# Batch statistics from second moments, keys folded into the query weights, and the expert stage without loops

**Trace summary.** The page is one execution under the profiler, slowest core; times in us unless marked ns, Lnnn a source line. Parts: engine busy times, 40 slices in busy tenths (PEclk is TensorE's granted clock), DMA queues, the critical chain, the costliest instruction groups (busy, mean ns, idle before and its releaser), DMA issues. The chain is left out here.

```text
span 2931.1 us, 40008 instructions
## 1 busy us (share of the span) xinstructions
PE 2483.0 (85%) x12832; PEld 1405.1 (48%) x12832; DVE 1890.2 (64%) x5660; ACT 1078.4 (37%) x2153; POOL 1659.6 (57%) x1343
## 2 busy tenths in 40 slices
PE   8997999999999999799947787676777777777777
PEld 6884555555555555377733333333333333333333
DVE  4335777777777776333367767676777677677774
ACT  3221555555555555422233233232332332322322
POOL 1110666666666667400047766766666767666674
PEclk9996999999999999899968888898888988888889
DMA  6644121212112120323169999999999999999997
GB/s 209 191 129 105 35 51 35 51 35 51 42 43 51 35 51 2 130 101 122 65 259 409 409 409 404 390 399 394 396 395 393 397 381 408 388 396 387 395 407 281
DMA packets 205423, 676.20 MB, mean 231 GB/s; under 512 B 25192, under 2 KB 26728, under 8 KB 199976
## 3 DMA queue, kind: packets, MB, share of 16 engines
q0 software_dynamic: 147456, 536.94, 46.6%
q1 hardware_dynamic: 57792, 137.13, 15.2%
HBM read 623.07 MB, written 50.91 MB: 230 GB/s over the span
## 5 line engine op out<-in xcount | busy, mean ns | idle before, releaser
L1313 PE MATMUL ex_acc<-ex_ring,ex_diag 128*128 128x512 f32 x2048 | 1010.1, 653 | 364.6 <-ACT ex_diag L1365 364.6
L1288 POOL DMA_INDIRECT ex_ring<-table,ex_idx x1024 | 982.6, 960 | 446.1 <-issue 315.0
L1488 DVE CUSTOM_DVE_ANT_0 ex_ring<-ex_ring,ex_xn 128x512 f32<-128x512 f32 x1024 | 641.9, 689 | 378.5 <-DMA ex_ring<-table,ex_idx 346.0
L1313 PEld LDWEIGHTS ex_acc<-ex_ring,ex_diag 128*128 128x128 f32 x2048 | 421.8, 211 | 932.9 <-issue 543.3
L571 POOL TENSOR_TENSOR at_pc<-at_pf 128x1024 f32<-128x1024 f32 x256 | 609.3, 2380 | 324.4 <-ACT at_pf L722 324.4
L737 DVE TENSOR_REDUCE at_mpart<-at_m_ps 128x1 f32<-128x512 f32 x978 | 611.4, 683 | 221.9 <-PE at_m_ps L595 217.6
L722 ACT ACTIVATE at_pf<-at_s_ps 128x1024 f32<-128x1024 f32 x512 | 496.3, 1021 | 450.0 <-PE at_s_ps L623 450.0
L1365 ACT ACTIVATE ex_diag<-ex_ident,ex_coef 128x128 f32<-128x128 f32 x1024 | 313.1, 388 | 314.2 <-DVE ex_coef L1507 311.1
L595 PE MATMUL at_m_ps<-at_ka,at_qa 100*128 100x512 f32 x978 | 378.4, 432 | 5.9 <-DVE at_mpart L742 1.5
L623 PE MATMUL at_s_ps<-at_qa,at_ka 102*128 102x512 f32 x1024 | 320.4, 399 | 0.3 <-ACT at_pf L722 0.2
L1360 ACT ACTIVATE ex_th<-ex_arg 128x8 f32<-128x8 f32 x128 | 26.7, 208 | 675.8 <-DVE ex_arg L1496 675.8
(11 more groups left out here) (134 smaller groups left out, 2190.7 us busy)
## 6 DMA issues: line engine op xcount, KB each, us to landing
at_ka<-ka_d SPq DMA_DIRECT2D x96, 256.0 KB
ex_ring<-table,ex_idx POOLq DMA_INDIRECT x1024, 8.2
at_qa<-qa_d SPq DMA_DIRECT2D x96, 128.0 KB
q_d<-mx_qs SPq DMA_DIRECT2D x12, 1024.0 KB, 4.0
ex_qt<-q_d SPq DMA_DIRECT2D x12, 1024.0 KB, 8.7
ao<-ctx_t SPq DMA_DIRECT2D x8, 1024.0 KB, 7.7
ka_d<-pj_hi SPq DMA_DIRECT2D x32, 256.0 KB, 3.0
ka_d<-pj_lo SPq DMA_DIRECT2D x32, 256.0 KB, 3.5
```

The costliest lines, as they stand in the source:

```text
L1288: pool.indirect_dma_start(ring[g % RG][:, k, :], None, table, bass.IndirectOffsetOnAxis(ap=idx[u][:, n:n + 1], axis=0),).then_inc(rows_in[ ...
L1313: last = pe.matmul(acc[u][:], diag[g % 2][k][:], ring[g % RG][:, k, D:EW], start=(g == 0 and k == 0), stop=(g == PH - 1 and k == TOPK - 1))
L1488: chain.mark(vec.tensor_tensor_reduce(down, down, xn[u][:], 1.0, 0.0, ALU.mult, ALU.add, hid[g % 2][:, k:k + 1]))
```

**Timings so far.**

| what | value |
|---|---|
| time, median of 3 runs | 2932.65 us (2931.84 to 2933.07) |
| profiled execution, its own time | 2932.91 us |
| its span in the trace | 2931.1 us |
| start of `mix` (first `mx_at`) | 1199.6 us |
| end of `mix`, first DMA issue of `experts` | about 1474 us |
| busy: PE, DVE, ACT, POOL | 85%, 64%, 37%, 57% |

**Reference program.**

```python
x = x + xattn(layernorm(x), ctx, ...)              # x: 2 x 1024 x 512, ctx: 2 x 2048 x 512
xn = layernorm(x)
q = xn @ w_q                                       # 512 -> 2048 = 2 sides x 8 heads x 128
mean, var = q.mean((0, 1)), q.var((0, 1))          # over all 2048 tokens
q = (q - mean) * rsqrt(var + 1e-5) * bn_gamma + bn_beta
sim = einsum('pbnhd,hkpd->pbnhk', q, keys)         # 128 keys per head and side
sx, ix = top_k(sim[0], 8); sy, iy = top_k(sim[1], 8)
scores, pk = top_k(all 64 sums sx + sy, 8)         # -> 8 expert numbers per head
h = gelu(einsum('bnd,bnhkd->bnhk', xn, down_embed[indices])) * softmax(scores)
out = x + einsum('bnhk,bnhkd->bnd', h, up_embed[indices])
```

**Change tried.**

- `mix` no longer forms queries. It keeps a running second moment `xn^T xn` (upper triangle, 1280 columns for each tile) in four PSUM banks, sums the tokens on GpSimd, and loads `w_q`, its transpose `f_wqt` (a new input) and the keys into the ring's memory, which now exists from `mix` on. It works in 16 tiles with all loops unrolled, and stores only `x2`; the normalization of each token stays in `norm`.
- `experts` starts with setup in two halves of four heads: mean and variance of each query column from `w_q`, its transpose and the second moment; gain and shift; `w_key = w_q * (gain * keys)` in float32, kept in `ao`; and a constant row for the shift.
- `SIM_AT` gives, for the head after whose matmuls a group of similarities stands, the tile ahead, half and side.
- Per tile it normalizes `x2` again on ScalarE, transposes it once, and multiplies it with `w_key`: four groups of four float32 products of 512 columns and one float32r product for the constant, in place of 16 products of 128 columns.
- The first gathers may use ring buffers 0 and 1; buffers 2 and 3 wait for the second half of the setup. `experts` has no loops any more, and tokens are taken in order.

```diff
 # mix, TensorE
-            def query(c, k):
...
-                    for w_part, x_part in ((wq_hi, xh), (wq_hi, xl), (wq_lo, xh)):
-                        last = pe.matmul(qp[k % 4][:], w_part[:, d, k * P:(k + 1) * P].bitcast(F32R),
...
+            def products(t):
                 pe.wait_ge(xn_made, t + 1)
+                for a in range(DC):
+                    last = pe.matmul(cp[a][:, a * P:D], xn[t % NB][:, a * P:(a + 1) * P], xn[t % NB][:, a * P:D],
+                                     start=(t == 0), stop=(t == NT - 1))
+                last.then_inc(cov_done, 1)
...
+            for t in range(NT + 2):
+                if t < NT:
+                    turn_attended(t)
+                if t >= 2:
+                    products(t - 2)
...
+                if t < NT:
+                    output(t)
 # experts, SyncE
-                sp.dma_start(qt[:].rearrange("p c t -> p (c t)"),
-                             q_d[bass.ds(tokens(t), 1), :, :, :].rearrange("o p c t -> (o p) (c t)")).then_inc(q_in, 16)
-                sp.dma_start(xn[u][:], xn_d[bass.ds(tokens(t) * P, P), :]).then_inc(x_in[u], 16)
 # experts, GpSimd
+            shift_keys(0)
+            for t in range(NT):
+                for g in range(PH):
+                    if t == 0 and g == 2:
+                        shift_keys(1)
+                        pool.wait_ge(w_full, 2 * PH)
 # experts, TensorE
+            def squares(half, k):
+                for a in range(DC):
+                    last = pe.matmul(zs[n % 3][:, a * P:D], w_nat[half][:, a, k, :], cov[:, a, a * P:D],
+                                     start=(a == 0), stop=(a == DC - 1))
...
+            def fold_weights(half, side):
...
+                    for k in range(4):
+                        last = pe.matmul(ws[half][n % 4][:, k * P:(k + 1) * P],
+                                         w_turned[half][:, side * 4 + k, a * P:(a + 1) * P],
+                                         keys_gain[:, side * 4 + k, :], start=True, stop=True)
...
-                for k, c in enumerate(HALVES[half]):
-                    pe.wait_ge(qn_made, t * QC + half * HQC + k + 1)
-                    last = pe.matmul(sim[c // 4][:, c % 4, :], qn[:, k, :], keys[:, c, :], start=True, stop=True)
+                pe.matmul(whole, pick_row[row, :].bitcast(F32R), const[row, half, :].bitcast(F32R),
+                          start=True, stop=False)
+                for d in range(DC):
+                    last = pe.matmul(whole, xt[:, d * P:(d + 1) * P], w_key[:, u, d, :],
+                                     start=False, stop=(d == DC - 1))
...
+        SIM_AT = {0: (1, 1, 1), 3: (2, 0, 0), 5: (2, 0, 1), 7: (2, 1, 0)}
+        TURN_AT = 2
 # experts, VectorE
+            for half in range(2):
+                statistics(half, chain)
+                affine(half, chain)
+                keep_weights(half, 0)
...
+                for g in range(half * HH, half * HH + HH):
+                    route_part(0, 0, g, chain)
             slot_weights(0, 0, chain)
+            for t in range(NT):
+                tile(t, t % 2, chain, routes=t + 1 < NT, before=t > 0)
```

More of the change, by code:

```diff
@@ L816, in _, with staging, flat @@
             take_output(NHEAD - 1, chain)
-def kept_queries(ao):
-    return ao[:].rearrange("p n q d -> p (n q d)").rearrange("p (c s t) -> p c s t", c=QC, s=TPC)
-def mix(nc, x, w_proj, w_q, ident_in, ao, rinv, x2_d, xn_d, q_d, mvq):
+def staging(ring_all):
+    def flat(g):
+        return ring_all[:, g, :, :].rearrange("p k e -> p (k e)")
+    HALF = QC // 2
+    W = DC * HALF * P
+    w_nat = [flat(g)[:, 0:W].rearrange("p (a k e) -> p a k e", a=DC, k=HALF) for g in (0, 3)]
+    w_turned = [flat(g)[:, W:2 * W].rearrange("p (k i) -> p k i", k=HALF) for g in (0, 3)]
+    keys = flat(2)[:, 0:2048].rearrange("p (h k n) -> p h k n", h=2, k=HALF)
+    cov = flat(2)[:, 2048:4096].rearrange("p (a j) -> p a j", a=DC)
+    mean_x = flat(2)[:, 4096:4608]
+    keys_gain = flat(2)[:, 4608:5632].rearrange("p (k n) -> p k n", k=HALF)
+    keys_shift = flat(2)[:, 5632:6656].rearrange("p (k n) -> p k n", k=HALF)
+    junk = [flat(2)[:, 6656 + 512 * u:7168 + 512 * u] for u in range(2)]
+    return w_nat, w_turned, keys, cov, mean_x, keys_gain, keys_shift, junk
@@ L832, in mix @@
+def mix(nc, x, w_proj, f_wq, f_wqt, keys_t, ident_in, ao, rinv, ring_all, norm, x2_d):
     with ExitStack() as ctx:
         sb, psum, sem = allocators(nc, ctx, "mx")
-        NCH = B * TQ // CH
-        ident = sb("ident", [P, P])
[L836 to L848, removed]
+        XB, NB = 4, 3
+        w_nat, w_turned, keys, cov, mean_x, _, _, _ = staging(ring_all)
+        spare = ring_all[:, 1, :, :].rearrange("p k e -> p (k e)")
+        wp = spare[:, 0:DC * D].rearrange("p (c e) -> p c e", c=DC)
@@ L849, in mix @@
+        xt = [spare[:, (DC + u) * D:(DC + 1 + u) * D] for u in range(XB)]
+        at = [spare[:, (8 + u) * D:(9 + u) * D] for u in range(2)]
+        att = [spare[:, (10 + u) * D:(11 + u) * D] for u in range(2)]
+        x2 = [spare[:, (12 + u) * D:(13 + u) * D] for u in range(NB)]
+        sums = spare[:, 15 * D:16 * D]
+        xn = [sb(f"xn{u}", [P, D]) for u in range(NB)]
+        ident = sb("ident", [P, P])
+        ones = sb("ones", [P, P])
         st = sb("st", [P, 6])
@@ L874, in mix @@
         xn_made = sem("xn_made")
[L875 to L883, removed]
+        cov_done = sem("cov_done")
+        sums_done = sem("sums_done")
+        mean_full = sem("mean_full")
+        rows_out = [sem(f"rows_out{u}") for u in range(NB)]
+        const_done = sem("const_done")
         passed = sem("passed")
         dve = sem("dve")
[L887 to L913, removed]
         block = ctx.enter_context(nc.Block())
@@ new lines, in stage @@
+            def stage(half):
+                for side in range(2):
+                    first = side * PH + half * 4
+                    here = slice(side * 4, side * 4 + 4)
+                    sp.dma_start(w_nat[half][:, :, here, :].rearrange("p a k e -> p a (k e)"),
+                                 f_wq.rearrange("(a p) e -> p a e", p=P)[:, :, first * P:(first + 4) * P]
+                                 ).then_inc(staged, 16)
+                    sp.dma_start(w_turned[half][:, here, :], f_wqt[:, first:first + 4, :]).then_inc(staged, 16)
+                    sp.dma_start(keys[:, half, here, :], keys_t[:, first:first + 4, :]).then_inc(staged, 16)
@@ new lines, in _ @@
+            sp.dma_start(ident[:], ident_in).then_inc(ident_here, 16)
+            sp.dma_start(wp, w_proj.rearrange("(c p) e -> p c e", p=P)).then_inc(wp_in, 16)
+            for t in range(XB):
+                load_x(t)
+            stage(0)
+            stage(1)
+            for t in range(NT):
+                store_rows(t)
+                if t + XB < NT:
+                    load_x(t + XB)
+            sp.wait_ge(staged, 16 * 12)
+            for u in range(NB):
+                sp.wait_ge(rows_out[u], 16 * len(range(u, NT, NB)))
@@ L965, in _ @@
         @block.gpsimd
         def _(pool):
[L967 to L976, removed]
@@ L1083, in _ @@
-            act.wait_ge(eps_done, 1)
-            chunks(act, front_part, query, prepare)
+            act.wait_ge(const_done, 2)
+            for t in range(NT + 1):
+                if t < NT:
+                    copy_attended(t)
+                if t >= 1:
+                    spread(t - 1)
+            act.wait_ge(cov_done, NT)
+            act.activation(cov[:, 0, P:D], cp[0][:, P:D], ACT.Copy, scale=2.0)
+            for a in (0, 3):
+                act.activation(cov[:, a, a * P:(a + 1) * P], cp[a][:, a * P:(a + 1) * P], ACT.Copy)
@@ L1146, in experts @@
-def experts(nc, table, keys_t, gamma_t, beta_t, ident_in, mvq, x2_d, xn_d, q_d, q_kept, out):
-    def tokens(t):
-        return t + NT - TPC if isinstance(t, int) and t < TPC else t - TPC
+            vec.memset(eps[:], EPS).then_inc(const_done, 1)
+            for t in range(NT):
+                normalize(t)
+            vec.wait_ge(cov_done, NT)
+            for a in (1, 2):
+                vec.tensor_scalar(cov[:, a, (a + 1) * P:D], cp[a][:, (a + 1) * P:D], 2.0, None, ALU.mult)
+                vec.tensor_copy(cov[:, a, a * P:(a + 1) * P], cp[a][:, a * P:(a + 1) * P])
@@ L1161, in experts @@
         ident = sb("ident", [P, P])
-        keys = sb("keys", [P, QC, NKEY])
         gam = sb("gam", [P, QC])
@@ L1165, in experts @@
         eps = sb("eps", [P, 1])
-        qsc = sb("qsc", [P, QC])
-        qbi = sb("qbi", [P, QC])
-        qt = sb("qt", [P, QC, P])
-        qn = sb("qn", [P, HQC, P])
-        xn = [sb(f"xn{u}", [P, D]) for u in range(2)]
-        x2 = [sb(f"x2{u}", [P, D]) for u in range(2)]
+        XB, NB = 4, 3
+        w_nat, w_turned, keys, cov, mean_x, keys_gain, keys_shift, junk = staging(ring_all)
+        w_key = ao[:].rearrange("p n q d -> p (n q d)").rearrange("p (u a n) -> p u a n", u=4, a=DC)
+        square = sb("square", [P, HQC])
+        mean_q = sb("mean_q", [P, HQC])
```

(204 more changed lines are left out.)

393 lines of the change are left out of this document (149 added, 244 removed).

**Estimate beforehand.** It took TensorE to bound the old mix stage and the gathers to bound the expert stream. From 2933 us, mix gains 130, setup loses 60 and the stream gains 55: 2808 us, 2745 to 2880 in 8 of 10 cases.

**Outcome.** The kernel now needs 6.3% less time.

| | before | after |
|---|---|---|
| median | 2932.39 us (4 runs) | 2749.31 us (4 runs, 2747.75 to 2749.90) |
| ratio | | 0.9372, 95% interval 0.9361 to 0.9384 |
| span of the profiled execution | 2931.1 us | 2747.7 us |

The change takes 183 us off. The span of each kernel can be cut at the same five events: the first instruction of `mix`, its last one on VectorE, the first gather, the first output addition (`ex_yo`, tile 0) and the last one (tile 15).

What follows compares the result with a forecast made beforehand.

Steps and rivals of the forecast that it cites:

- The mix stage: Old mix stage of 274 us, bound by TensorE mainly through the query product: new stage takes 140 us, 130 us gained.
- 7 us of TensorE a tile, 113 us in all: New mix stage: TensorE work left for transposes, output products and second-moment products in 16 token tiles.
- with a lower clock at the start and the waits between engines I take 140 us: New mix stage: TensorE's 113 us raised to 140 us for a slower clock at first and waits between engines.
- The setup: Start of the expert stage: variance products, reductions, key folding and longer similarities ahead of the first gather lose 60 us.
- The stream: Expert stage after its start: bound by the gathers, 55 us gained from loads of queries and normalized tokens dropped.
- 43 us: Expert stream: time of the 12.6 MB of queries and 4.2 MB of normalized tokens no longer loaded, at 392 GB/s.
- this allowance: Expert stream: 55 us taken, between 43 us for bytes and 100 us, as added TensorE work can hold ring buffers longer.
- the case that the dips in the DMA rate come with the query loads: Expert stream: if dips below 409 GB/s came with the query loads too, the gain would be 100 us.
- 409 GB/s where nothing disturbs it: Expert stream of the old kernel: DMA rate when undisturbed, against 392 GB/s over 1432 us.
- TensorE as the danger: Expert stream: ring waits for TensorE; at 96 us a tile 1536 us instead of 1432, kernel near 2967 us; slower 0.08.
- 81 us of TensorE a tile: Expert stream: wider similarities add about 14 us a tile, so TensorE's 66 us of 89 become 81 of 86.

**Why the prediction was right in direction and short in size.**

Measured: 2749.3 us, 183 us less than before; predicted were 2808 us, with 2745 to 2880 as the range. The main cause of the gain is the query product that left the `mix` stage, which bound it on TensorE: the stage went from 273.8 to 109.9 us, 164 us less. The expert stage's stream (from the first to the last output addition) gave 87 us; the setup in front of it took 68 us back. The forecast missed by 59 us: 34 in `mix` and 32 in the stream on one side, 8 in the setup on the other. The time lies only 4 us above the lower end of the range, and 45 us of the stream's gain came from two things that the prediction did not have, so that the range held is in part luck.

**The mix stage (predicted: 130 us gained; measured: 164).** The prediction said that TensorE bounds the old stage, which was right, and that 7 us of TensorE a tile, 113 us in all, remain. The new stage took 109.9 us and TensorE was busy for 100.4 of them, at a granted clock of 0.97, so this term was 13 us too large. The step that failed is mainly the one after it, "with a lower clock at the start and the waits between engines I take 140 us": it added 27 us, and TensorE was idle for 9.5. TensorE was busy for 88.3 of the 90 us from 1210 to 1300 us, at a granted clock of 1.00. The order of the new stage, which puts the second-moment products of a tile two tiles back between the transposes and the output product of the present one, is the likely reason; no run tries another order. That TensorE was the bound before is shown by a run: with only one of the three parts of the query product the old kernel took 2844.0 us, 88 us less for 512 matmul records, and the stage shrank from 273.8 to 185.9 us. There the covered waits did come out, and TensorE's busy share fell from 92 to 76%.

The price can be read from the two traces as a difference: TensorE's busy time in the stage fell from 253.0 to 100.4 us, though four small products a tile came in, and its idle time from 20.8 to 9.5 us. Most of that idle time went at the start: from 1210 to 1240 us TensorE was busy for 18 us before and for 28 us after. The means of the records mislead here: those of the query product show 390 to 427 ns each, but they overlap, and 768 of them would be more than the whole stage. The Trainium skill, TensorE: Matmul & The Clock Gate, section Wait — 56ns, not 53.3ns?, gives 215.7 ns from start to start for 512 columns at the full clock; an estimate by it is 166 us for the 768 records. The trace agrees to a few per cent: the query product's records start 0.23 us apart, and with 512 of them gone TensorE's busy time fell by 111.6 us, 0.218 us each. The stage gave back less, 0.17 us each, since waits were laid bare.

**The setup (predicted: 60 us lost; measured: 68).** The variance products, the folding and the first similarities put the first gather 57.2 us behind the end of `mix` instead of 20.7, and the second half of the setup, which stands in front of the first tile's dots on VectorE, adds 32 us to the first tile. In that stretch GpSimd, which issues the gathers, waited 10.3 us for the two ring buffers that held weights and 22.8 us for buffers that only an accumulation could free; before, such waits came to 0.9 us. With only one of the four products of each similarity left in the new kernel the first tile ended 15 us earlier; a part of the loss is therefore float32 similarities that nothing hides.

**The stream (predicted: 55 us gained; measured: 87).** The prediction took the gathers as the bound, and put bytes no longer loaded at 43 us. That held: without the query loads the kernel before took 2900.4 us, 32 us less, and the token loads are worth 10 us more, as the rest of a run in which queries, tokens and the ring's place together took 76.2 us off the stream, of which queries and place had given 32.7 and 33.7 us alone. The other 12 us of the 55 were an allowance between 43 us and the 100 us that it gave for the case that the dips in the DMA rate come with the query loads. They don't: without the loads the rate still fell from 409 to 340 GB/s at places, so this allowance had no ground. And it missed the two other parts altogether.

- *The ring's place, 34 us.* The four ring buffers started 32 bytes past a multiple of 256 in SBUF; the change moved them to a multiple of 256. With the small tensor ahead of them put behind them, the kernel before took 2896.6 us, 35.5 us less, and the rate between dips rose from 409 to 419 GB/s. Queries and tokens moved by the same 32 bytes, but the shorter gather packets alone come to an estimate of 31 us. The prediction read "409 GB/s where nothing disturbs it" as the ceiling of the DMA engines. It was the rate at this address. The Trainium skill, DMA: Bandwidth & Descriptors, section How a descriptor splits into AXI transactions, says of reads that a transaction has to start at a 256-byte boundary, and that a descriptor which starts elsewhere pays for the bytes from the boundary below it.
- *The loops, 11 to 13 us.* With the ring's place and the bytes already as in the new kernel, writing out the expert stage's loops took it from 2855.5 to 2842.3 us. With loops VectorE stood still for 5.5 to 5.7 us at each turn of its loop, 31 us in 900 us with smaller ones, for no other engine and no gather; without them those pauses are gone. In each of the five an 8 KB packet moved in the DMA queue for instructions 2.1 us before the engine went on. A wait for instructions would fit that, but it is not shown, nor is it shown that VectorE's loop, of the five that were written out, is the one that cost the time.

Ring's place 33.7, queries 32.7, tokens 9.8 and loops 11.0 make 87.2 us of the 87.5 us; the tokens' part is a remainder, so what is tested is that the old kernel with all four comes within 0.3 us of the new stream.

**TensorE as the danger (predicted: slower at 2967 us if the ring waits for it).** It did not happen. TensorE's busy share in the stream went from 74% to 91%, and yet the new kernel's stream took 1229.3 us with all similarity products and 1231.1 us with a quarter of them, and 1229.6 us in the old kernel with the old similarities, once it had the ring's place, the bytes and no loops. The prediction's 81 us of TensorE a tile came out at about 75 of 82 us. It priced the added matmuls at the clock of the old stream, which was granted at 0.87 on average. In the new stream the grant was 0.95, so that the work took less time each: the accumulation's records were busy for 0.49 us each before and 0.47 us after. Nor did the ring wait longer for TensorE: GpSimd's waits for the accumulation to free a buffer fell from 101.4 to 26.9 us in the 900 us, and the DMA engines stayed full.

**What to carry to other kernels.**

Where an engine is busy throughout a stage, price the new stage by that engine's own sum, and add waits only where its order leaves a wait uncovered. Where DMA is the bound, look at the time of one packet and at the level between the dips: the level depends on where the destination lies, and here a tensor of 4 bytes a partition ahead of the buffers cost more (35.5 us) than twelve loads of 1 MB (32 us). A change that moves buffers changes that too, whatever it is meant for, so compare the levels before a gain is put down to the bytes.

**What the runs showed that was not expected.**

- A gather into buffers 32 bytes past a multiple of 256 in SBUF ran at 409 GB/s between dips, into buffers at a multiple of 256 at 419 GB/s: packets of 4 KB at a median of 162 and 159 ns. The buffers' place was worth 35.5 us of 2932.
- Writing out the expert stage's loops was worth 13 us, though all engines but DMA had time to spare, and though most engines take a turn only every second tile. With loops VectorE paused for 5.5 to 5.7 us at each turn, each time with an 8 KB packet in the instruction queue 2.1 us before it went on.
- TensorE took on 114 us more busy time in 900 us (704.6 to 818.6 us) at no cost to a stream bound by DMA: 1229.6 us with the old similarities and 1229.3 us with the new ones.
